# Graph-attention values of both directions by one product, with the four turn strings rewritten

**Profile.** How to read it: one execution, slowest core, us unless ns; L and a number is a source line. 1 busy time by engine, 2 the same in 40 slices (tenths; PEclk the granted TensorE clock), 3 DMA queues, 4 the chain that set the end, 5 groups by cost and what they waited for, 6 DMA issues and landing times.

```text
span 137.4 us, 3159 instructions; the slowest of 8 cores (134.5 to 137.4 us)
## 1 busy us (share of the span) xinstructions
PE 110.6 (81%) x1268; PEld 86.9 (63%) x1268; DVE 97.9 (71%) x243; ACT 57.0 (41%) x111; POOL 44.2 (32%) x56
## 2 busy tenths in 40 slices
PE   0599977999999998616999769889999799777650
PEld 0596753687876885504788547668767598665440
DVE  0229799758969989878577979896973436558853
ACT  3880003727258853202246308111544724683430
POOL 6100036191000000629349423584025432226230
PEclk9999955599999999995599999999999999999999
DMA  3999999994199000000000000000000000001021
GB/s 95 197 315 276 281 279 266 255 419 183 22 234 205 7 0 7 0 0 0 0 0 0 0 0 2 5 2 0 0 5 0 5 0 0 5 0 43 5 76 38
DMA packets 4878, 11.07 MB, mean 81 GB/s; under 512 B 504, under 2 KB 3448, under 8 KB 4480
## 3 DMA queue, kind: packets, MB, share of 16 engines
q1 hardware_dynamic: 4304, 10.50, 27.6%
q10 hardware_dynamic: 560, 0.38, 1.3%
HBM read 10.33 MB, written 0.55 MB: 79 GB/s over the span
## 4 chain that ended last, share of the span: by engine, by line
PE 36%; DMA 18%; DVE 16%; issue 16%; ACT 8%; POOL 4%; SPq 0%; ACTq 0%; DVEq 0%; POOLq 0%
PE bank L527 11%; DMA sample_rows<-kept 8%; PE bank L536 6%; DMA kept<-side_rows 6%; DMA x<-in_x 4%; PE bank L793 3%; PE bank L543 3%; PE bank L581 3%; ACT q1t L419 2%; ACT vbd L507 2%; POOL rstd L321 2%; PE bank L836 1%; PE bank L632 1%; PE bank L619 1%; PE bank L571 1%
## 5 line engine op out<-in xcount | busy, mean ns | idle before, releaser
L527 PE MATMUL bank<-ht,w 128*128 128x256 f32 x48 | 14.7, 470 | 1.1 <-ACT ht L458 1.1
L527 PEld LDWEIGHTS bank<-ht,w 128*128 128x128 f32 x48 | 11.1, 239 | 4.6 <-ACT ht L458 1.5
L536 PE MATMUL bank<-w,ht 128*128 128x256 f32 x48 | 12.3, 403 | 0.9 <-ACT ht L490 0.9
L372 POOL TENSOR_TENSOR z<-z,max 128x320 f32<-128x320 f32 x8 | 5.8, 727 | 19.1 <-DVE max L1176 18.9
L527 PE MATMUL bank<-orow,w 128*128 128x80 f32 (+1 forms) x64 | 11.3, 330 | 0.1
L536 PEld LDWEIGHTS bank<-w,ht 128*128 128x128 f32 x48 | 9.4, 203 | 2.8 <-ACT ht L490 1.3
L333 POOL TENSOR_TENSOR x<-h,sample_rows 128x512 f32<-128x512 f32 x2 | 2.5, 1264 | 24.5 <-DVE h L1041 24.5
L527 PEld LDWEIGHTS bank<-orow,w 128*128 128x128 f32 x64 | 9.5, 191 | 1.1 <-ACT orow L493 0.3
L321 POOL TENSOR_TENSOR rstd<-mv,neg_half 128x2 f32<-128x2 f32 x8 | 5.9, 740 | 9.7 <-DVE mv L974 5.6
L571 PE MATMUL bank<-small,x 128*128 128x2 f32 x16 | 3.7, 352 | 5.3 <-DMA x<-in_x 5.3
L836 PE MATMUL bank<-vbd,probt 128*64 128x68 f32 x128 | 5.6, 229 | 2.3 <-ACT probt L517 2.3
(11 more groups left out here) (163 smaller groups left out, 272.8 us busy)
## 6 DMA issues: line engine op xcount, KB each, us to landing
w<-in_w SPq DMA_DIRECT2D x2, 1024.0 KB, 15.9
w<-in_w SPq DMA_DIRECT2D x1, 1792.0 KB, 25.3
sample_rows<-kept SPq DMA_DIRECT2D x2, 768.0 KB, 9.0
rowvec<-in_rowvec SPq DMA_DIRECT2D x1, 902.0 KB, 14.8
adj<-in_adj SPq DMA_DIRECT2D x1, 880.0 KB, 21.8
first_w<-in_first_w SPq DMA_DIRECT2D x1, 768.0 KB, 16.4
first_w<-in_first_w SPq DMA_DIRECT2D x1, 512.0 KB, 7.1
cond_row<-in_cond SPq DMA_DIRECT2D x2, 256.0 KB, 19.0
```

Of the source, the lines that this page charges most:

```text
L372: pool.tensor_tensor(zz, zz, bc(max3[g][:, u % 2, :], 2, NG), ALU.add).then_inc(s["l3_sub", g], 1)
L527: i = pe.matmul(dst[:, mh * n:(mh + 1) * n], W(name, k, mh * P, mh * P + P), rhs(k), start=(k == 0), stop=(k == KC - 1))
L536: i = pe.matmul(dst[:, t * C:(t + 1) * C], src[:, k, t * P:(t + 1) * P], W(name, k), start=(k == 0), stop=(k == KC - 1))
```

**Starting point.**

| what | value |
|---|---|
| time, median of 3 runs | 139.15 us (138.23 to 139.25) |
| profiled execution, slowest core | span 137.4 us (cores from 134.5 to 137.4) |
| PE busy | 110.6 us, 81% |
| DVE busy | 97.9 us, 71% |
| ACT busy | 57.0 us, 41% |
| POOL busy | 44.2 us, 32% |

**Reference program.**

```python
kv = self_feat[:, :20]
qh = (self_feat @ Wq[d].T + bq[d]).reshape(B, N, 16, 16)
kh = (kv @ Wk[d].T + bk[d]).reshape(B, 20, 16, 16)
aff = einsum('bnhd,bmhd->bnhm', qh, kh) / 4
w = softmax(where(mask[d], aff, NEG) + label_bias[d], axis=-1)
out_t = einsum('bnhm,bmf->bnhf', w, kv)
out = einsum('bnhf,hgf->bnhg', out_t, Wout[d]) + bout[d]
...
result = x + relu(self_feat + out(d=0) + out(d=1))
```

**Patch.** The loop over directions in `values()` goes: the moving operand now spans both directions (two adjacent matrices of `w`), so one product writes 128 columns instead of two writing 64 each. The same numbers land at the same places of the bank. All four turn strings are other ones; the steps within a group and their number are as before.

```diff
 ORDER = {
-    "act": "pipiia0ia01a00110101001001101a11010010001010a011010011010001010101a10aa110101111",
-    "pool": "iia001i1a0i0001ia110010010a11010101100011001a111",
-    "pe": "pqppqqappqqpqpaq0a0010a0111100010a1001a10011a0110a10110001001000a010110110010100100101010100101111100010aa11111001111",
-    "dve": "ppqppqqpqpqa0a010a1010a000011111100010011110jj10001a11000001000001001101j101110a1j011011001011100001111100111",
+    "act": "pipai0ia1000aa1a1001001a00011101111000000110101110011i00100010a0110110111101a011",
+    "pool": "i010aa1ii00i011010000a01111101010i00011a1011101a",
+    "pe": "pqppqpqpapqqpqaq0a0010a01111000010010010101101111a10000000100a110a1101a100110010010a0a11a0010011011100101111011011011",
+    "dve": "ppqppqpqpaq0qa001a1001j0001101110001a011100j11010011a0000010a0000110011011101110101jj101011001010011011110011",
 }
@@
                 def values():
                     o = WEIGHTS.index("L3o0")
                     for b in range(GB):
-                        for d in range(2):
-                            for k in range(KC):
-                                for h in range(HQ):
-                                    heads = w[:, o + d, k, :].rearrange("p (q h e) -> p q h e", h=HQ, e=D)[:, :, h, :]
-                                    at = (b * 2 + d) * HQ * D
-                                    i = pe.matmul(C_[KEY * h:KEY * h + NG, at:at + HQ * D], sft_b[:, k, b, 0:NG], heads,
-                                                  start=(k == 0), stop=(k == KC - 1), tile_position=(0, KEY * h))
+                        for k in range(KC):
+                            for h in range(HQ):
+                                heads = w[:, o:o + 2, k, :].rearrange("p d (q h e) -> p d q h e", h=HQ, e=D)[:, :, :, h, :]
+                                at = b * 2 * HQ * D
+                                i = pe.matmul(C_[KEY * h:KEY * h + NG, at:at + 2 * HQ * D], sft_b[:, k, b, 0:NG], heads,
+                                              start=(k == 0), stop=(k == KC - 1), tile_position=(0, KEY * h))
                     i.then_inc(s["l3_v", g], 1)
```

**Estimate beforehand.** The bound was taken as the chain that ended last, through TensorE and both values blocks in the last layer. 139.15 - 0.4 (product) - 0.2 (strings) = 138.5 us, range 136.8 to 140.5.

**Effect.** Run time went up by 3.6%.

| kernel | time, median | range |
|---|---|---|
| before, same chip | 138.89 us (5 runs) | 138.23 to 139.25 |
| changed | 145.69 us (5 runs) | 143.53 to 151.28 |

The ratio of changed to before is 1.0358 (95% interval 1.0299 to 1.0418), about 143.9 us beside 138.9. The ratio leaves out the three of the five changed runs in which the cores of a die were late at a visibly lower granted clock, while the plain median contains them.

A forecast was written before the change was run, and what follows sets the result against it.

The forecast's parts named there:

- What a values block saves: Last layer, TensorE: half the records at 107 ns each make 1.7 us a block, about 0.27 us saved.
- the other bound: Values blocks: a column costs at most 62 / 64 = 0.97 ns, so the saving could be near nothing.
- What the product is worth in the end: Merged values product on the last layer's chain, once per group: 0.4 us saved for both groups.
- The pause of 1.42 us: Before the weighing in the last layer: an in-order engine waits on one group while the other's work is ready.
- The strings: New interleaving on all four engines: worth 0.2 us on average, with a spread over 1 us either way.
- The tail: End of TensorE's order: group 1's values at nearly the same point, last turns still group 1's, group 0's last steps later.
- The slower way that it named: Two more in-order waits on the chain add 2.8 us, giving 141.3 us; chance of over 1% slower: 0.2.

The follow-up runs named there:

- two partial fixes: Changed kernel with only the early GpSimd wait (group 0's x1b): 143.86 us; with only the later ones (outb_row sums, group 0's bout sum): 142.09 us.

**Why the prediction was wrong.**

The prediction was 138.5 us (136.8 to 140.5), with a time within 1% of before as the likeliest case (0.5) and 0.2 for one slower by over 1%; the change made the kernel 3.6% slower, about 143.9 us.

**The main cause of the measured outcome** is GpSimd's new turn string. It puts large SBUF sums directly behind the small reciprocal root that VectorE waits for, so VectorE's next SBUF step starts together with the sum and stands still for it: the normalising instructions took 776 ns each on average in place of 410, and VectorE was busy 6.8 us longer with the same instructions. With only waits added that hold these sums back until VectorE's step is done, the changed kernel went from about 143.9 to 140.1 us. That is about 3.8 us of the 5.0 us lost (at least 2.1 us, by the single runs that lie closest); the median of the eight cores' spans went from 141.0 to 135.7 us, where it is 136.0 in the old kernel. With GpSimd's new string alone in the old kernel the time was 143.4 us. There the string costs by its order as well: the same added waits left it at 144.2 us, and moving two turns brought it to 141.0 us.

**What a values block saves.** The prediction took a column as 0.7 ns and 17 ns as fixed per record, and so 0.27 us saved per block. Measured: 60 ns for 64 columns and 119 ns for 128, so 0.92 ns a column and about 1 ns fixed. The blocks took 1.87 and 1.92 us after and 1.91 before. The term was mis-sized by a slope drawn from the product of 80 columns with 128 stationary columns, at 126 ns or 1.6 ns a column; the one of 256 columns takes 0.97 ns a column, near the 0.92 ns of the values. That the weight loads hide less behind the shorter product is the likely reason, and isn't tested. The prediction did name the other bound (0.97 ns a column, a saving near nothing), and that is what came.

**What the product is worth in the end.** Forecast 0.4 us; with the product merged and all old strings the kernel gained 0.6 us (ratio 0.9955). That the size was near is luck, as the reason was wrong. What goes is a stop of 0.81 to 1.42 us that every core of the old kernel has behind the second values block, and that is gone with 128 matmul records and as many weight loads fewer.

**The pause of 1.42 us.** The prediction read it as an engine that waits on one group while the other is ready. But the profile's row said "issue", which is no wait that the profile shows, and the pause stood inside one run of equal products. The likely cause is the loading of TensorE's instructions: on all 8 cores of the old kernel a transfer of code begins 1.0 to 1.5 us after the block's start, and with the merged product, where nothing stops, only 3.0 us after it or later.

**The strings.** The prediction valued them at a gain of 0.2 us with a spread of over 1 us; they cost 5.6 us (a ratio of 1.0358 for the full change, divided by the 0.9955 of the merged product alone). This is the step that failed. It compared only TensorE's string, and only its end, and took the rest as a spread around nothing. The tail was indeed no worse: the changed kernel was 5.0 us late at group 1's input to the last layer and 4.3 us at the end. The loss lay on GpSimd, 32% busy, whose string was not read. With its large operations laid beside VectorE's steps, `x<-x,outb_row` right behind a root could have been seen.

**The slower way that it named** was in-order waits, at 141.3 us. Such waits exist: in the old kernel with GpSimd's new string, moving two of group 1's turns ahead of group 0's root brought the time from 143.4 to 141.0 us. But in the full change, holding sums back with no turn moved gave back more, about 3.8 us. And the named way fell 2.6 us short, as it had no term for steps that stand still while they run. TensorE's clock adds something on some cores: four of eight ran partly at 1.2 GHz between 90 and 100 us, and two pieces took 4.72 us there in place of 3.08. These four took 140.8 to 141.7 us and the other four 139.9 to 141.1, so it isn't what made the loss.

**What stays open.** The changed kernel with the sums held back is still 1.7 us above the one with the product alone. By the median core only 0.6 us of that are left (135.7 against 135.1 us), so most of it lies in the spread of the cores: in one execution they took 133.3 to 138.2 us, and the late ones had the lower mean clock (0.924 at 138.2 us, 0.969 at 133.3 us). Why the clock differs so among its cores was not tried. Two meetings also remain in it (0.65 us at 75.9 and 0.85 us at 89.3 us), and group 1's second layer stands later in the order (its k maximum at 82.2 us, 75.5 before). How much a single meeting costs apart from what it delays was not isolated: in the old kernel four spare sums cost 2.5 to 3 us when they met VectorE's normalising steps, and as much when each was held back behind its step, where they met other steps and delayed GpSimd's own work. Nor was it measured what the other three strings cost by themselves.

**What to carry to other kernels.**

When a schedule is rewritten, read what runs at the same time on VectorE and GpSimd, on the engine that is least busy too: a large SBUF operation of GpSimd belongs beside VectorE steps that read PSUM or reduce, not right behind the small result that starts an SBUF step. If busy time grows at an equal instruction count, compare mean lengths by group before looking at the order. Count what merging instructions saves by columns, and look at "issue" gaps inside runs of small instructions: they may be stalls in loading code. When a time is that of the slowest core, look at the median core as well: it showed here that two partial fixes add up.

**What the runs showed of the hardware.**

- A VectorE step on SBUF (2 instructions, 128x256 f32) that started with a GpSimd sum of 1.27 us took 1.67 us in place of 0.73. Steps that read PSUM did not stretch: the four instructions of `kbd<-bank,small` from 31.1 us on took 0.74 us each, while a GpSimd sum of 1.28 us ran from 31.3 us. Nor did a reduction from SBUF: with the sums held back, `kmax<-q1t` took 0.68 us at 82.2 us while a sum began at 82.45 us.
- It works the other way round as well. In the changed kernel with the sums held back, a GpSimd sum met a VectorE step of 1760 elements that had begun first, and took 3.01 us in place of 1.28. That step itself took 2.74 us in place of 1.98, as it had begun during GpSimd's sum before:

```profile
32.44 2.74 DVE L957 TENSOR_TENSOR adjw<-adj,rowvec 128x1760 f32<-128x1760 int32 x1
```

```profile
30.97 2.35 POOL L314 TENSOR_TENSOR outb_row<-cond_row,rowvec 128x1024 f32<-128x1024 f32 x1
33.29 3.01 POOL L331 TENSOR_TENSOR x1b<-x,rowvec 128x512 f32<-128x512 f32 x1
```

- f32 products on four 32-column tiles side by side took 60 ns a record for 64 columns and 119 ns for 128: the columns decide, not the number of records. The second of two blocks of 256 short instructions (matmuls and weight loads) in 1.9 us was followed by a stop of 0.81 to 1.42 us on every core, probably in TensorE's instruction supply.
